# Decoder layer in fp32: the last slots of cross attention, their transfers and the routing of rows are dealt out anew among the engines

## The edit

- Slots 124 and 125 are moved together by 16 transfers of 128 KB, all issued by SyncE (`move_pair`), behind the low parts of slot 122. ScalarE issues nothing for them. For slots 126 and 127 it issues its half as before, but after the high parts and copies of the step.
- The odd low parts of the last slots go from VectorE to POOL.
- POOL scales the rows of quads 0, 1 and 2 between its low parts; it used to scale quads 0 and 1 behind its own low parts, and ScalarE quads 2 and 3. The scatters stay behind everything else on POOL.
- `ROUTING` has most steps of quads 0 to 2 one step later. TensorE does positions and logits ahead of the weighted sum of the step and all transposes behind it. ScalarE does a quad's exponentials ahead of its rows.

```diff
--- before.py
+++ after.py
@@ -931,10 +931,10 @@
         END = SLOTS + 14
         OUTPUTS = {(30, 0): 3, (30, 1): 3, (31, 0): 7, (31, 1): 7}
         SUMS = {(30, 0): 3, (30, 1): 4, (31, 0): 7, (31, 1): 7}
-        ROUTING = {"transposes": (0, 2, 4, 8), "copies": (0, 2, 4, 8), "logits": (1, 3, 5, 9), "choose": (2, 3, 5, 9),
-                   "positions": (3, 4, 6, 10), "place": (3, 4, 6, 11),
-                   "statistics": (None, None, 4, 8), "root": (1, 1, 4, 8), "scale": (1, 2, 4, 9), "rows": (1, 2, 5, 9),
-                   "exp": (3, 3, 5, 10)}
+        ROUTING = {"transposes": (0, 2, 5, 8), "copies": (0, 2, 5, 8), "logits": (1, 3, 6, 9), "choose": (2, 4, 6, 9),
+                   "positions": (3, 5, 7, 10), "place": (4, 6, 8, 11),
+                   "statistics": (None, None, 5, 8), "root": (2, 2, 5, 8), "scale": (2, 3, 5, 9), "rows": (3, 4, 6, 9),
+                   "exp": (4, 4, 6, 10)}
 
         def place_of(i):
 
@@ -975,8 +975,10 @@
 
             if r < 2 * LAST:
                 eng.wait_ge(lo_ready, r + 1)
+            elif r % 2:
+                eng.wait_ge(lo_ready, r // 2 + LAST + 1)
             else:
-                eng.wait_ge(lo_last, r - 2 * LAST + 1)
+                eng.wait_ge(lo_last, r // 2 - LAST + 1)
 
         def chunks_of(s):
 
@@ -1023,6 +1025,14 @@
             dst = last_moved if p == SLOTS - 1 else moved[:, p % MRING]
             eng.dma_start(dst[32 * b:32 * b + 32, a].rearrange("p j n -> p (j n)"),
                           tq[32 * a:32 * a + 32, g % 2, b, keys].rearrange("p j m n -> p (j m n)")) \
+                .then_inc(arrived[g // 8][q], 16)
+
+        def move_pair(eng, p, a, b):
+
+            g, q = divmod(p, GT)
+            keys = slice(q * JT // GT, (q + 2) * JT // GT)
+            eng.dma_start(moved[32 * b:32 * b + 32, p % MRING:p % MRING + 2, a].rearrange("p r j n -> p r (j n)"),
+                          tq[32 * a:32 * a + 32, g % 2, b, keys].rearrange("p (r j) m n -> p r (j m n)", r=2)) \
                 .then_inc(arrived[g // 8][q], 16)
 
         def unit_moved(r):
@@ -1081,7 +1091,15 @@
                 g, q = divmod(p, GT)
                 if p == 0:
                     sp.wait_ge(chunk_lo, FIRST)
+                if p == SLOTS - 3:
+                    continue
                 sp.wait_ge(tr_done, 2 * (GT * g + GT - 1) + q // 2 + 1)
+                if p == SLOTS - 4:
+                    low_until(sp, 2 * (p - MRING) + 3)
+                    for d in range(4):
+                        for a in (0, 2, 1, 3):
+                            move_pair(sp, p, a, a ^ d)
+                    continue
                 if MRING <= p < SLOTS - 1:
                     for r in (0, 1):
                         low_until(sp, 2 * (p - MRING) + r)
@@ -1154,10 +1172,10 @@
 
             def scatter(q):
                 pool.wait_ge(slot_ready, q + 1)
-                if q < 2:
+                if q < QUADS - 1:
                     pool.wait_ge(scaled, q + 1)
                 else:
-                    pool.wait_ge(last_scaled, q - 1)
+                    pool.wait_ge(last_scaled, 1)
                 for i in range(4 * q, 4 * q + 4):
                     pool.indirect_dma_start(xe, bass.IndirectOffsetOnAxis(sloti[:, i:i + 1], 0), rows[:, place_of(i)], None,
                                             bounds_check=E * CAP - 1, oob_is_err=False).then_inc(scattered, 16)
@@ -1183,18 +1201,21 @@
 
             for c in chunks_of(-1):
                 chunk_low(c)
-            for s in range(LAST + LAG - 1):
+            for s in range(END):
                 p = s - LAG + 1
-                if 0 <= p:
+                if 0 <= p < LAST:
                     low_part(2 * p)
+                    low_part(2 * p + 1)
+                elif LAST <= p < SLOTS:
                     low_part(2 * p + 1)
                 if s < SLOTS:
                     for c in chunks_of(s):
                         chunk_low(c)
                 if s == SLOTS - 5:
                     constants()
-            for q in range(2):
-                scale_rows(q)
+                for q in due("rows", s):
+                    if q < QUADS - 1:
+                        scale_rows(q)
             for q in range(QUADS):
                 scatter(q)
             pool.wait_ge(scattered, 16 * TILES)
@@ -1391,8 +1412,7 @@
                 if s < SLOTS:
                     transpose(s, 0)
                 elif LAST <= s - LAG + 1 < SLOTS:
-                    for r in (0, 1):
-                        low_part(2 * (s - LAG + 1) + r)
+                    low_part(2 * (s - LAG + 1))
                 for q in due("statistics", s):
                     for k in range(2):
                         row_stats(SLOTS // GT - 4 + q, k)
@@ -1541,9 +1561,10 @@
                     scores(s)
                 for n in among(s):
                     project_q(n)
-                if s == SLOTS:
-                    for k in range(2):
-                        row_transposes(0, k)
+                for q in due("positions", s):
+                    positions(q)
+                for q in due("logits", s):
+                    row_logits(q)
                 for g, k in halves_of_groups[-4:-2]:
                     if output_slot(g, k) == s:
                         out_project(g, k)
@@ -1552,14 +1573,9 @@
                 for g, k in halves_of_groups[:-4] + halves_of_groups[-2:]:
                     if output_slot(g, k) == s:
                         out_project(g, k)
-                for q in due("positions", s):
-                    positions(q)
-                for q in due("logits", s):
-                    row_logits(q)
                 for q in due("transposes", s):
-                    if q:
-                        for k in range(2):
-                            row_transposes(q, k)
+                    for k in range(2):
+                        row_transposes(q, k)
 
         @block.scalar
         def _(act):
@@ -1637,7 +1653,7 @@
             def high_part(r):
                 g, q = r // 8, r // 2 % GT
                 if r % 2 == 0:
-                    act.wait_ge(arrived[g // 8][q], MOVES * (g % 8 + 1))
+                    act.wait_ge(arrived[g // 8][0 if r // 2 == SLOTS - 3 else q], MOVES * (g % 8 + 1))
                 if r >= PRING:
                     act.wait_ge(pv_done, r - PRING + 1)
                 act.activation(quadrants(pT[HI], r), unit_moved(r), ACT.Copy).then_inc(hi_ready, 1)
@@ -1715,11 +1731,11 @@
                 if GT <= p <= SLOTS and p % GT == 0:
                     copy_oT(p // GT - 1)
                 m = s - AHEAD
-                issued = 0 <= m < SLOTS
+                issued = 0 <= m < SLOTS and m not in (SLOTS - 4, SLOTS - 3)
                 for k in range(2):
                     if 0 <= p + 1 < SLOTS:
                         high_part(2 * p + 2 + k)
-                    if issued:
+                    if issued and s < SLOTS:
                         move_two(m, k)
                 for n in among(s)[:1]:
                     copy_out(n)
@@ -1728,8 +1744,8 @@
                 for k in range(2):
                     if s < SLOTS:
                         exponential(s, k)
-                    if issued:
-                        move_two(m, 2 + k)
+                        if issued:
+                            move_two(m, 2 + k)
                 for n in among(s)[1:]:
                     copy_out(n)
                 if s < SLOTS:
@@ -1738,14 +1754,17 @@
                 for q in due("copies", s):
                     for k in range(2):
                         copy_zt(q, k)
+                if issued and s >= SLOTS:
+                    for k in range(4):
+                        move_two(m, k)
                 for q in due("root", s):
                     row_root(q)
+                for q in due("exp", s):
+                    row_exp(q)
                 for q in due("rows", s):
-                    if q >= 2:
+                    if q == QUADS - 1:
                         table(0, ACT.Exp)
                         scale_rows(q)
-                for q in due("exp", s):
-                    row_exp(q)
             expert_high(w1p, w1s)
             expert_high(w2p, w2s)
             table(1, ACT.Gelu_apprx_tanh)
```

## The program it belongs to

```python
def _L0_xattn_ref(x, context, Wq, Wk, Wv, Wout, bout):        # 8 heads of 128, 2048 queries, 2048 keys
    sim = jnp.einsum('hid,hjd->hij', qh, kh) * SCALE
    mean = jnp.mean(sim, axis=-1, keepdims=True)
    sim = (sim - mean) * ATTN_MATRIX_SCALE + mean
    attn = jax.nn.softmax(sim, axis=-1)
    out = jnp.einsum('hij,hjd->hid', attn, vh)
    ...
    return jnp.einsum('bni,iq->bnq', out, Wout) + bout

def _L0_ffn_ref(x, router_w, w1, w2):                          # 8 experts, 256 rows each at most
    logits = x_flat @ router_w
    probs = jax.nn.softmax(logits, axis=-1)
    expert_idx = jnp.argmax(probs, axis=-1)
    gate = jnp.take_along_axis(probs, expert_idx[:, None], axis=1)[:, 0]
    onehot = jax.nn.one_hot(expert_idx, E, dtype=jnp.float32)
    pos_all = jnp.cumsum(onehot, axis=0) - 1.0
    ...
    keep = (pos < C).astype(x_flat.dtype)
    expert_in = expert_in.at[expert_idx, pos_c].add(x_flat * keep[:, None])
    hidden = jax.nn.gelu(jnp.einsum('ecd,edf->ecf', expert_in, w1))
    expert_out = jnp.einsum('ecf,efd->ecd', hidden, w2)
    y = expert_out[expert_idx, pos_c] * (gate * keep)[:, None]

x = x + _L0_attn_ref(_layernorm(x), ...)                       # fast-weight memory, 16 heads of 64
x = x + _L0_xattn_ref(_layernorm(x), ctx_768, ...)
x = x + _L0_ffn_ref(_layernorm(x), ...)
```

## Baseline

| | us |
|---|---|
| median of three runs | 1452.08 (1450.62 to 1453.71) |
| the profiled execution's own time | 1452.08 |
| its span in the profile | 1450.3 |
| last exponential begins | 1272.83 |
| last scatter issued | 1338.59 |
| first expert transpose on TensorE | 1345.00 |

### Its profile

How to read it: one execution, slowest core, us unless ns; L and a number is a source line. 1 busy time by engine, 2 the same in 40 slices (tenths; PEclk the granted TensorE clock), 3 DMA queues, 4 the chain that set the end, 5 groups by cost and what they waited for, 6 DMA issues and landing times.

```text
span 1450.3 us, 22156 instructions
## 1 busy us (share of the span) xinstructions
PE 1338.4 (92%) x7244; PEld 1090.6 (75%) x7244; DVE 1122.6 (77%) x1711; ACT 943.8 (65%) x1325; POOL 881.6 (61%) x535
## 2 busy tenths in 40 slices
PE   3999999988999899999999999999999999984898
PEld 3778788886788677777777777777777777773897
DVE  6779988967613688888888888888898888966454
ACT  3544434125555588878777878878878778756674
POOL 1400012115322389988989988989989889865353
PEclk9999999999999899999999999999999999987899
DMA  9102014025565677777777777777777777785572
GB/s 277 17 7 66 1 35 119 24 65 189 198 198 196 188 200 206 204 195 198 204 190 193 211 187 199 207 187 203 207 191 205 191 183 203 169 217 210 187 247 86
DMA packets 196543, 241.42 MB, mean 166 GB/s; under 512 B 58595, under 2 KB 101989, under 8 KB 196432
## 3 DMA queue, kind: packets, MB, share of 16 engines
q1 hardware_dynamic: 132128, 143.13, 35.0%
q10 hardware_dynamic: 62256, 91.04, 23.7%
q0 software_dynamic: 2048, 5.90, 1.1%
HBM read 64.79 MB, written 41.32 MB: 73 GB/s over the span
## 4 chain that ended last, share of the span: by engine, by line
PE 35%; ACTq 16%; ACT 12%; DVE 6%; issue 5%; POOL 2%; DMA 1%; SPq 0%; DVEq 0%; POOLq 0%
ACTq L1024 14%; PE xa_S L1476 12%; PE xa_O L1493 6%; ACT xa_probs L1649 5%; PE xa_Y L1430 5%; ACT xa_pT L1643 4%; PE ex_H L1946 3%; PE ex_Y L1958 3%; PE xa_O L1430 3%; DVE xa_mxp L1269 2%; PE xa_Y L1505 2%; ACTq L1615 2%; POOL xa_pT L1152 1%; DVE xa_tq L1282 1%; DVE hall L1303 1%
## 5 line engine op out<-in xcount | busy, mean ns | idle before, releaser
L1152 POOL TENSOR_TENSOR xa_pT<-xa_moved,xa_pT 128x1024 fp32r<-128x1024 f32 x246 | 585.6, 2402 | 48.7 <-ACT xa_pT L1643 47.9
L1476 PE MATMUL xa_S<-xa_kT,xa_qT 128*128 128x512 f32 x1536 | 398.0, 408 | 34.7 <-ACT xa_probs L1649 32.7
L1493 PE MATMUL xa_O<-xa_pT,xa_v 128*128 128x512 f32 x1536 | 379.2, 396 | 3.3 <-DVE xa_pT L1325 3.3
L1476 PEld LDWEIGHTS xa_S<-xa_kT,xa_qT 128*128 128x128 f32 x1536 | 284.6, 190 | 128.8 <-ACT xa_probs L1649 64.5
L1282 DVE STREAM_TRANSPOSE xa_tq<-xa_probs 128x1024 f32<-128x1024 f32 x256 | 316.9, 1238 | 40.2 <-ACT xa_probs L1649 38.6
L1493 PEld LDWEIGHTS xa_O<-xa_pT,xa_v 128*128 128x128 f32 x1536 | 291.0, 190 | 70.5 <-DVE xa_pT L1325 3.7
L1649 ACT ACTIVATE xa_probs<-xa_S,xa_mx_nb_rinv 128x1024 f32<-128x1024 f32 x256 | 285.9, 1117 | 73.8 <-DVE xa_mx_nb_rinv L1272 45.5
L1643 ACT ACTIVATE xa_pT<-xa_moved 128x1024 fp32r<-128x1024 f32 x254 | 267.3, 1059 | 73.7 <-issue 61.1
L1267 DVE TENSOR_REDUCE xa_mx_nb_rinv<-xa_S 128x1 f32<-128x1024 f32 x128 | 155.6, 1216 | 74.7 <-PE xa_S L1476 72.8
L1269 DVE TENSOR_REDUCE xa_mxp<-xa_S 128x1 f32<-128x1024 f32 x128 | 157.6, 1231 | 20.3 <-PE xa_S L1476 20.1
L467 PE MATMUL fw_pp<-fw_hT,fw_wqk 128*128 128x512 f32 x384 | 100.3, 411 | 9.9 <-DVE fw_F L613 8.3
(11 more groups left out here) (228 smaller groups left out, 1798.7 us busy)
## 6 DMA issues: line engine op xcount, KB each, us to landing
xa_moved<-xa_tq ACTq DMA_DIRECT2D x1016, 64.0 KB, 2.1
xa_moved<-xa_tq SPq DMA_DIRECT2D x1016, 64.0 KB, 2.1
heads_k<-ci_outs SPq DMA_DIRECT2D x32, 256.0 KB, 2.0
heads_v<-ci_outs SPq DMA_DIRECT2D x32, 256.0 KB, 2.3
heads_q<-ci_outs SPq DMA_DIRECT2D x32, 256.0 KB, 2.3
xa_chunk<-heads_v ACTq DMA_DIRECT2D x32, 256.0 KB, 3.0
ex_w1s<-in_L_ffn_w_dram SPq DMA_DIRECT2D x8, 1024.0 KB, 6.9
ex_w2s<-in_L_ffn_w_dram SPq DMA_DIRECT2D x8, 1024.0 KB, 9.4
```

What stands on the lines that cost most here:

```text
L1152: pool.tensor_tensor(quadrants(pT[LO], r), unit_moved(r), quadrants(pT[HI], r).bitcast(F32), ALU.subtract).then_inc(lo_ready, 1)
L1476: last = pe.matmul(S[:, k], qT[a][:, i // GT % 2, q], kT[b][h % 2][:, k * 512:(k + 1) * 512], start=(n == 0), stop=(n == 2))
L1493: last = pe.matmul(O[:], v[a][:, j * P:(j + 1) * P], pT[b][:, r % PRING, k], start=(j == 0 and n == 0), stop=(j == JT - 1 and n == 2))
```

## A guess before measuring

POOL's last scatter was taken to set the end: 41.5 us of work behind slot 125's low part (about 1306.5) ends at 1348, some 8 us later, taken as 6 for possibly faster pairs: 1458 us, between 1451 and 1464; slower 0.69.

## On the chip

Change in run time: +1.2%.

The changed kernel took 1471.03 us (median of four, 1467.11 to 1472.35); the kernel before took 1452.89 beside it. The ratio is 1.0118, with a 95% interval of 1.009 to 1.0147: slower by about 17 us (the medians are 18.1 apart), where 5 were forecast and 11 was the upper bound.

The account below looks back on a forecast made before the run.

Parts of the forecast that it names:

- Where the end is set: On POOL: its last scatter, issued at 1338.59 and done at 1339.6 us before the change, sets the end.
- What was removed: 16 ScalarE issues, its scaling of one quad, half of VectorE's last low parts; none of it ended last.
- The start of the paired transfers: Moves of slots 124 and 125 wait for POOL's second low part of slot 122, to 1280.05; arrival near 1292.
- The credit for faster pairs: Transfers of slots 124 and 125: much faster than 6 us a slot brings 3 to 5 us back; 6 taken.
- The prediction's own sum: POOL's work behind slot 125's low part, 41.5 us, ends at 1348, some 8 us later than before.
- Slot 125's high part: On ScalarE, behind slot 124's high part, copies, slot 126's issues and roots: starts near 1302 instead of 1292.9.
- POOL without a gap: On POOL from about 1306.5: scaling 14.6, low parts 4.8, scatters 15.3 and 6.8, 41.5 us in all, ending at 1348.

## Review

### Why the direction was right and the size wrong

**The main cause.** The experts can start only when the last of 16 scatters has landed. The change put the last low parts and the scaling of quad 2 ahead of all scatters on POOL, which works in the order of its program. The scatters then run as one block of 23.1 us (1338.26 to 1361.40 us) that could not start before slot 127's second low part and quad 2's scaling were done. With this part of the change alone the kernel took 1462.95 us, 0.69% more than before (0.45 to 0.92%), and the stretch from the last exponential to the first expert transpose grew by 7.1 us. That is the largest of the parts tried alone, by the stretch and by the ratio, though the interval of the ratio touches that of the next one. The rest is a later drain of the last slots: with the paired transfers alone 4.2 us (0.37%, 0.26 to 0.49), and with positions and logits ahead of the weighted sum on TensorE alone 4.6 us (0.29%, 0.11 to 0.47). Another 2.5 us (0.21%) are left when transfers, TensorE's order and POOL's share are all put back. They belong to the later steps of the routing, quad 0's transposes behind the weighted sum and ScalarE's new order, which no run separates. These four make 18.4 us of stretch, and together 16.7 were measured: if the single profiles can be trusted to that, they overlap a little.

**Putting one part back brought little.** With POOL's old share put back, the changed kernel still took 1468.88 us and the stretch lost only 3.2 us, since quad 3's slots were computed 72.7 us after the last exponential instead of 59.0. With positions and logits put back behind the weighted sum it lost 5.6 us, with the 64 KB transfers put back 2.4, with both put back 10.4. Two chains had grown side by side, POOL's block and the routing held up by TensorE and the transfers; taking one away lays the other bare. Device times of the one-part-back kernels (1468.9, 1467.9 and 1467.9 us) lie too close to rank the parts there, and the ranking above rests on the parts tried alone.

**Where the end is set: right.** The prediction said that POOL's scatters set the end and that the new work on POOL would push them out. In the changed kernel the chain of waits runs over them: from slot 126's low part at 1321.73 us to the last scatter it lies on POOL, but for a wait of 1.6 us for VectorE. The part that fell short was how far.

**What was removed: no gain, as said.** The prediction gave nothing for the 16 issues taken from ScalarE, on the ground that they are not what ended last. In the kernel before the chain did run over these issues, from 1274.74 to 1286.1 us. But the paired transfers took their place in it: ScalarE now waited 11.42 us for them.

**The start of the paired transfers: right.** It was put at the end of slot 122's second low part. SyncE issued its first pair at 1285.41, and that low part ended at 1280.63 + 4.71 = 1285.34 us. The 12 us from there to slot 124's high part were met as well: it began at 1297.49, 12.1 us later. In the Trainium skill, DMA: Bandwidth & Descriptors, section "Issuing engines are not separate DMA queues", transfers started by different engines share the same 16 DMA engines. This case agrees: one queue with 128 KB pairs, issued one each 0.64 us (15 in 9.67), needed 12.1 us for two slots, where two queues with 64 KB had taken 6.0 us a slot.

**The credit for faster pairs: wrong.** The prediction's own sum gave 8 us, and 2 were taken off in case the pairs ran much faster. They did not: two slots took 12.1 us, against the 12 of the sum.

**Slot 125's high part: 2.7 us too late in the sum.** It was expected 29.2 us after the last exponential and began after 26.5. ScalarE's eight issues of slot 126 took 5.0 us as expected, but ran beside its high parts and copies, which the sum had put ahead of them.

**POOL without a gap: the step that failed.** Behind slot 125's low part the prediction counted 41.5 us of work for POOL (three scalings of 4.9, two low parts of 2.4, sixteen scatters in 22.1) and took POOL to be busy all through. The work was 42.7 us: 14.9 of scaling, 4.7 of low parts, 23.1 of scatters. But from the end of that low part at 1309.0 to 1361.4 us 52.4 passed: POOL idled 7.9 us ahead of slot 126's low part and 1.6 ahead of quad 2's scaling. So the last scatter ended 83.3 us after the last exponential, where the sum had 75.2 and the kernel before 66.7. The wait of 7.9 us came from TensorE. Its program now has the positions of quad 0 ahead of slot 124's weighted sum. These waited for a choice that came late itself: behind the paired transfers, ScalarE's eight issues of slot 126 and its roots, and a VectorE operation that took 2.2 us beside POOL's low part. TensorE stood idle for 17.1 us, for the last 7.2 of them with slot 124's operands ready (from 1302.0 us). Only four half-slot buffers exist, so slot 126's high part waited for slot 124's sum until 1319.3. With positions and logits put back behind the sum, that high part began 9.4 us sooner, POOL's wait of 7.9 us was gone, and the stretch fell by 5.6 us. The diff showed that order, and the prediction priced only ScalarE's and POOL's programs.

The idle time also made the work behind it a little dearer. At the positions and logits the granted clock was down, and the 16 logits took 3.56 us, against 1.93 in the kernel before. The windows of the changed kernel and of the one before follow. The columns are the window, its length, the busy time of TensorE, of its weight loads, of VectorE, ScalarE and POOL, the granted clock (1.00 for 2.4 GHz, 0.50 for 1.2, a mean where it changed), the DMA share and GB/s:

```profile
1291.00:1309.20 18.20, 1.17 (x10) 0.84 (x8) 5.69 (x16) 6.93 (x10) 4.95 (x3) 0.59 0.79 188
1309.20:1313.50 4.30, 4.25 (x20) 4.28 (x21) 0.83 (x5) 0.00 (x0) 4.30 (x4) 0.50 1.05 344
```

```profile
1290.00:1300.60 10.60, 7.52 (x23) 6.04 (x23) 7.51 (x25) 5.99 (x14) 10.60 (x7) 0.68 0.87 225
1300.60:1302.80 2.20, 2.20 (x21) 2.20 (x21) 0.04 (x1) 0.00 (x0) 1.28 (x2) 1.00 1.00 362
```

TensorE had been busy 1.17 of 18.2 us when the clock stood at its lower level. In the kernel before, the output projection and slot 124's sum ran ahead of the logits and met the lower clock in their place (0.68 on average from 1290.0 to 1300.6 us). The same work from start to end (positions, logits, projection, the sums of slots 124 and 125) took 12.5 us before and 14.0 after. So the net price is small, by this estimate 1.5 us.

### What to carry to other kernels

When work is dealt out anew among engines that each run their program in order, follow every engine's program through the stretch, not only the one that ends last. Look above all at what a newly placed wait stands in front of: an instruction that waits for another engine's late result holds up work whose operands are ready, and a small ring of buffers passes that on. Work that used to fill the last engine's waits should stay in them; gathered behind its other duties it becomes one block at the end.

### What the runs showed of the hardware that was not expected

Some operations of VectorE and POOL hold each other up. In the timeline of the changed kernel a group of three VectorE additions on 128 x 8 elements, which otherwise takes 0.6 us, took 2.60 us, while POOL's low part of slot 125 ran from 1306.68 to 1309.02:

```profile
1306.45 2.60 DVE L1380 TENSOR_TENSOR ex_pre<-ex_pre,ex_oh 128x8 f32<-128x8 f32 x3
...
1349.67 2.29 DVE L1399 TENSOR_TENSOR ex_w1p<-ex_w1s,ex_w1p 128x2048 fp32r<-128x2048 f32 x1 [0.93 <-issue]
1350.02 2.80 POOL L1180 DMA_INDIRECT expert_in<-ex_z,ex_sloti  x1 [0.31 <-issue]
```

The other way round, a scatter took 2.80 instead of 0.97 us beside a 2.29 us subtraction on VectorE. With POOL's old share put back, no low part of POOL ran there: the same three additions took 0.71 us, and quad 0's positions began 29.3 instead of 31.1 us after the last exponential. Not every pair of operations does this: in the changed kernel an addition at 1309.56 us took 0.15 us while POOL scaled rows (1309.01 to 1313.84). The Trainium skill, SBUF — State Buffer, section "SBUF: two separate sides", says that the two share a pair of ports under an exclusive lock that one of them holds for a whole instruction; the rows with long operations fit that, and no run here tested it by itself.

So giving POOL a long low part next to a chain of small VectorE operations lengthens that chain too. With the roots of quads 0 and 1 taken one step earlier, quad 0's positions came 4.5 us forward and not the 8 that were expected, and 1.9 of the missing 3.6 us are one such operation (2.10 us instead of 0.16).
